# Six feed-forward passes of 512 tokens with attention spread over their weight-tile slots, in place of separate stages

## The edit

The first stage stays. After it come six passes of 512 tokens (two for the rest of the first feed-forward, four for the second), each of 132 slots. A slot is one weight tile and 16 matmuls of 512 columns, in two halves of eight. Passes 0 to 3 carry one quarter of attention each, as 129 steps spread over the slots: values and projections of keys and all queries (steps 0 to 28), scores to values product (29 to 96), output product (97 to 128). A step is split in two, and its parts stand ahead of the halves of the slot and between them. Feed-forward has PSUM banks 0 to 3, scores and rotary permutation 4 and 5, all transposes bank 6, and values, projections, value products and outputs bank 7. ACT takes tanh in place of the sigmoid. The weight tiles have six buffers instead of eight, all weights of attention share two. Casts of the attention weights move to the end of the first stage and the start of pass 0. The core of the diff:

```diff
+NV8 = 6
+PASSES = 6
+SLOTS = 132
+STEP_B, STEP_C, STEPS = 29, 97, 129
...
+    def slot_of(p, e):
+        s0 = 17 if p == 0 else 0
+        return s0 + e * (SLOTS - s0) // STEPS
+    STEPS_AT = [[[e for e in range(STEPS) if slot_of(p, e) == s] for s in range(SLOTS)]
+                for p in range(4)] + [[[] for s in range(SLOTS)] for p in range(2)]
+    LN_JOBS = [[(16 + k, 1 + 3 * k) for k in range(4)] + [(20 + k, 104 + 3 * k) for k in range(4)],
+               [(24 + k, 3 + 3 * k) for k in range(8)], [(32 + k, 3 + 3 * k) for k in range(8)],
+               [(40 + k, 3 + 3 * k) for k in range(4)], [(44 + k, 3 + 3 * k) for k in range(4)], []]
...
+    HQ_JOB = (16, 20, 24, 32)
+    HT_JOB = (8, 12, 28, 36, 40, 44)
...
+    def acc_free(pe, qt, kind, k):
+
+        if kind == "V" and k > 0:
+            pe.wait_ge(s_ve, qt * 8 + k)
+        elif kind == "V" and qt > 0:
+            pe.wait_ge(s_ores, qt * 32)
+        elif kind == "V":
+            pe.wait_ge(s_resid, 32)
+        elif kind == "P" and k == 0:
+            pe.wait_ge(s_ve, qt * 8 + 8)
+        elif kind == "P" and k <= NKV:
+            pe.wait_ge(s_kst, qt * 4 + k)
+        elif kind == "P":
+            pe.wait_ge(s_qst, qt * 16 + k - NKV)
+        elif kind == "AV" and k == 0:
+            pe.wait_ge(s_qst, qt * 16 + 16)
+        elif kind == "AV":
+            pe.wait_ge(s_oe, qt * 32 + k)
+        elif kind == "O" and k == 0:
+            pe.wait_ge(s_oe, qt * 32 + 32)
+        elif kind == "O":
+            pe.wait_ge(s_ores, qt * 32 + k)
...
-    def pe_ffn(pe, ph):
-        pe.wait_ge(s_ht, 16 * 8 * ph)
-        for ft in range(FC):
-            w8_wait(pe, w8_x1(ph, ft))
-            if ft >= 1:
-                pe.wait_ge(s_sg, ph * FC + ft)
-            elif ph == 2:
-                pe.wait_ge(s_ores, 128)
-            else:
-                pe.wait_ge(s_resid, ph * 32)
-            pe_up(pe, w8_x1(ph, ft), 0, s_x1)
-            w8_wait(pe, w8_x2(ph, ft))
-            if ft >= 1:
-                pe.wait_ge(s_hid, ph * FC + ft)
-            pe_up(pe, w8_x2(ph, ft), 1, s_x2)
-            n = ln_at(ft, 2, LN_BASE[ph]) if LN_BASE[ph] else None
-            if n is not None:
-                ln_transpose(pe, n)
-        pe_down(pe, ph)
+    def pe_ffn_half(pe, p, s, half):
+        v = p * SLOTS + s
+        W = v8(v)
+        if half == 0:
+            pe.wait_ge(s_w8[(v + 4) % NV8], 16 * (v // NV8 + 1))
+        if s < 2 * FC:
+            ft, second = divmod(s, 2)
+            b = 2 * second + ft % 2
+            if half == 0:
+                if s == 0:
+                    pe.wait_ge(s_ht, 64 * (p + 1))
+                if ft >= 2:
+                    pe.wait_ge(s_hid if second else s_sg, FC * (p + 1) + ft - 1)
+                elif p == 0:
+                    pe.wait_ge(s_resid, 24 + b + 1)
+                else:
+                    pe.wait_ge(s_resid, 32 + (p - 1) * 16 + 12 + b + 1)
+            for k in range(8 * half, 8 * half + 8):
+                ins = pe.matmul(bank(b), W[:, k * P:(k + 1) * P], HT4[:, 0:4, k, :],
+                                start=(k == 0), stop=(k == DC - 1))
+            if half == 1:
+                ins.then_inc(s_x2 if second else s_x1, 1)
+        else:
+            dc, q = divmod(s - 2 * FC, QUADS)
+            if dc == 0 and half == 0:
+                pe.wait_ge(s_hid, FC * (p + 1) + 4 * q + (4 if q < QUADS - 1 else 4))
+            for t in (2 * half, 2 * half + 1):
+                if q == 0 and dc == 0:
+                    pe.wait_ge(s_hid if t > 1 else s_sg, FC * (p + 1) + 43 + t % 2)
+                elif q == 0:
+                    pe.wait_ge(s_resid, 32 + p * 16 + (dc - 1) * 4 + t + 1)
+                for f in range(4):
+                    k = q * 4 + f
+                    ins = pe.matmul(bank(t), HIDP[:, k * 512 + t * P:k * 512 + (t + 1) * P],
+                                    W[:, f * 512:(f + 1) * 512],
+                                    start=(k == 0), stop=(k == FC - 1))
+                if q == QUADS - 1:
+                    ins.then_inc(s_y, 1)
+                elif t == 3:
+                    ins.then_inc(s_w3u, 1)
...
+    def pe_transpose_p(pe, qt, m, gi):
+        j = qt * 4 + m % 4
+        if gi >= n_groups(j):
+            return
+        G = tr_p[qt, m] + gi
+        pe.wait_ge(s_asc, asc_after[qt, m] - n_groups(j) + gi + 1)
+        pe.wait_ge(s_trE, G)
+        for k in range(8 * gi, min(8 * gi + 8, j + 1)):
+            ins = pe.transpose(TRP[:, (k - 8 * gi) * P:(k - 8 * gi + 1) * P],
+                               pb(qt * 64 + m, k * P, (k + 1) * P), idn[:])
+        ins.then_inc(s_tr, 1)
+    def pe_step_a(pe, qt, e):
+        if NKV + 4 < e < STEP_B:
+            pe_perm(pe, qt, e - 9)
+        elif STEP_B <= e < STEP_C:
+            i = e - STEP_B
+            if i >= LAG + 2 and (i - LAG - 1) % 2 == 1:
+                pe_av(pe, qt, (i - LAG - 1) // 2)
+            if LAG <= i < 64 + LAG:
+                pe_transpose_p(pe, qt, i - LAG, 0)
+            if i < 64:
+                pe_scores(pe, qt, i, (0, 1))
+    def pe_step_b(pe, qt, e):
+        if e < 8:
+            pe_v(pe, qt, e)
+        elif e < 28:
+            pe_proj(pe, qt, e - 8)
+        elif STEP_B <= e < STEP_C:
+            i = e - STEP_B
+            if LAG <= i < 64 + LAG:
+                pe_transpose_p(pe, qt, i - LAG, 1)
+            if i < 64:
+                pe_scores(pe, qt, i, (2, 3))
+        elif e >= STEP_C:
+            pe_o(pe, qt, e - STEP_C)
+    def pe_pass(pe, p):
+        for s in range(SLOTS):
+            steps = STEPS_AT[p][s]
+            n = LN_AT[p].get(s - 2)
+            if n is not None:
+                ln_transpose(pe, n, (0,))
+            if steps:
+                pe_step_a(pe, p, steps[0])
+            pe_ffn_half(pe, p, s, 0)
+            if n is not None:
+                ln_transpose(pe, n, (1,))
+            if steps:
+                pe_step_b(pe, p, steps[0])
+            for e in steps[1:]:
+                pe_step_a(pe, p, e)
+            pe_ffn_half(pe, p, s, 1)
+            for e in steps[1:]:
+                pe_step_b(pe, p, e)
...
-    def act_ffn(act, ph):
-        for ft in range(FC):
-            act_sigmoid(act, ph, ft, 0)
-            if LN_BASE[ph]:
-                n = ln_at(ft, 0, LN_BASE[ph])
-                if n is not None:
-                    ln_sqrt(act, n)
-                n = ln_at(ft, 3, LN_BASE[ph])
-                if n is not None:
-                    ln_evict(act, n)
+    def act_tanh(act, p, ft):
+        act.wait_ge(s_x1, FC * (p + 1) + ft + 1)
+        if ft < 2:
+            act.wait_ge(s_resid, 32 + p * 16 - 3 + ft + 1)
+        else:
+            act.wait_ge(s_hid, FC * (p + 1) + ft - 1)
+        act.activation(out=XI[:, (ft % 2) * 512:(ft % 2 + 1) * 512], in_=bank(ft % 2),
+                       func=AF.Tanh, scale=-0.5).then_inc(s_sg, 1)
...
+    def act_pt(act, qt, m, gi):
+        j = qt * 4 + m % 4
+        if gi >= n_groups(j):
+            return
+        G = tr_p[qt, m] + gi
+        bn = min(8, j + 1 - 8 * gi)
+        act.wait_ge(s_tr, G + 1)
+        if m >= 2:
+            act.wait_ge(s_av, qt * 32 + m // 2)
+        act.activation(out=PT3[:, 8 * gi:8 * gi + bn, (m % 2) * P:(m % 2 + 1) * P],
+                       in_=TRP[:, 0:bn * P], func=AF.Copy).then_inc(s_trE, 1)
+    def act_step(act, qt, e):
+        if e < 8:
+            act_v(act, qt, e)
+        elif e < 28:
+            act_stage(act, qt, e - 8)
+        elif STEP_B <= e < STEP_C:
+            i = e - STEP_B
+            if i >= LAG + 2 and (i - LAG - 1) % 2 == 1:
+                act_av(act, qt, (i - LAG - 1) // 2)
+            if LAG <= i < 64 + LAG:
+                act_pt(act, qt, i - LAG, 0)
+            if 1 <= i <= 64:
+                act_exp(act, qt, i - 1)
+            if LAG <= i < 64 + LAG:
+                act_pt(act, qt, i - LAG, 1)
+    def act_pass(act, p):
+        for s in range(SLOTS):
+            if s < 2 * FC and s % 2 == 1:
+                act_tanh(act, p, s // 2)
+            if s - 2 in LN_AT[p]:
+                ln_evict(act, LN_AT[p][s - 2])
+            for e in STEPS_AT[p][s]:
+                act_step(act, p, e)
+            if s in LN_AT[p]:
+                ln_sqrt(act, LN_AT[p][s])
...
+    def dve_hid_pass(dve, p, ft):
+        dve.wait_ge(s_x2, FC * (p + 1) + ft + 1)
+        dve.wait_ge(s_sg, FC * (p + 1) + ft + 1)
+        dve.scalar_tensor_tensor(out=HIDP[:, ft * 512:(ft + 1) * 512],
+                                 in0=XI[:, (ft % 2) * 512:(ft % 2 + 1) * 512], scalar=1.0,
+                                 in1=bank(2 + ft % 2), op0=ALU.add, op1=ALU.mult).then_inc(s_hid, 1)
+    def dve_step(dve, qt, e):
+        if 9 <= e < STEP_B:
+            dve_rope(dve, qt, e - 9)
+        elif STEP_B <= e < STEP_C:
+            i = e - STEP_B
+            if 2 <= i < 66:
+                dve_recip(dve, qt, i - 2)
+            if i < 64:
+                dve_scores(dve, qt, i)
+        elif e >= STEP_C:
```

(200 more changed lines are left out.)

870 lines of the change are left out of this document (272 added, 598 removed).

## The program it belongs to

```python
def ffn(x, w1, w2, w3):                     # weights rounded to -1, 0, 1 by their mean magnitude
    x1, x2 = x @ quantize(w1).T, x @ quantize(w2).T
    return (sigmoid(x1) * x2) @ quantize(w3).T
x = x + 0.5 * ffn(layernorm(x), w1, w2, w3)
x = x + attention(layernorm(x), Wq, Wk, Wv, Wo)     # rotary embedding, causal softmax
x = x + 0.5 * ffn(layernorm(x), w1, w2, w3)
```

## The kernel as it stood

| | |
|---|---|
| Time, median of 3 runs | 5705.26 us (5193.66 to 5891.62) |
| Profiled execution, its own time | 5199.02 us |
| Its span on the slowest core | 5197.5 us |
| PE busy in the span | 4749.8 us (91%) |
| DVE, ACT, POOL busy | 1620.7, 1308.1, 626.7 us |
| Spans of the 8 cores | 5182.4 to 5197.5 us, granted clock 0.985 to 0.987 |

### One profiled run, no edit

How to read it: one execution, slowest core, us unless ns; L and a number is a source line. 1 busy time by engine, 2 the same in 40 slices (tenths; PEclk the granted TensorE clock), 3 DMA queues, 4 the chain that set the end, 5 groups by cost and what they waited for, 6 DMA issues and landing times.

```text
span 5197.5 us, 70081 instructions; the slowest of 8 cores (5182.4 to 5197.5 us)
## 1 busy us (share of the span) xinstructions
PE 4749.8 (91%) x25814; PEld 2405.5 (46%) x25814; DVE 1620.7 (31%) x2817; ACT 1308.1 (25%) x1790; POOL 626.7 (12%) x898
## 2 busy tenths in 40 slices
PE   0599989999999999779899888799999999999999
PEld 0244434444444444436566555544444444444444
DVE  1455667541111000345667566111110000000000
ACT  5543331001111000355667678011110000000000
POOL 0000111110000000113344444100000000000000
PEclk9999999999999999989999999899999999999999
DMA  8999999754343234233524223411112321111132
GB/s 283 312 335 310 332 334 315 237 189 110 92 102 98 61 106 146 82 132 125 177 91 148 87 86 114 149 59 62 63 55 80 103 96 39 39 39 39 43 106 77
DMA packets 199053, 708.29 MB, mean 136 GB/s; under 512 B 26496, under 2 KB 42880, under 8 KB 154752
## 3 DMA queue, kind: packets, MB, share of 16 engines
q1 hardware_dynamic: 161856, 576.89, 34.5%
q0 software_dynamic: 36864, 126.91, 7.4%
HBM read 618.76 MB, written 126.88 MB: 143 GB/s over the span
## 4 chain that ended last, share of the span: by engine, by line
PE 80%; DMA 9%; issue 4%; DVE 4%; ACT 1%; SPq 0%; POOL 0%; DVEq 0%; ACTq 0%; POOLq 0%
PE PS L456 42%; PE PS L476 23%; PE PS L556 5%; PE PS L575 3%; DMA RING<-w1t 2%; PE PS L604 2%; DMA RING<-w2t 2%; DMA RING<-w3t 2%; PE PS L666 2%; PE PS L624 1%; DMA X2D<-TXO 1%; DVE stats L390 1%; DVE SB L966 1%; DMA LX<-X1D 1%; DMA RES<-w1t 1%
## 5 line engine op out<-in xcount | busy, mean ns | idle before, releaser
L456 PE MATMUL PS<-HT,W 128*128 128x512 bf16 x11264 | 2450.8, 380 | 41.0 <-DVE HID L839 29.8
L456 PEld LDWEIGHTS PS<-HT,W 128*128 128x128 fp8e4 x11264 | 1102.8, 98 | 1377.3 <-issue 66.1
L476 PE MATMUL PS<-W,HID 128*128 128x512 fp8e4 x5632 | 1216.2, 379 | 7.1 <-DVE HID L839 7.1
L476 PEld LDWEIGHTS PS<-W,HID 128*128 128x128 bf16 x5632 | 550.7, 98 | 672.5 <-issue 8.9
L839 DVE TENSOR_TENSOR HID<-HID,PS 128x1024 bf16<-128x1024 bf16 x176 | 214.6, 1219 | 1637.0 <-PE PS L456 1637.0
L692 ACT ACTIVATE HID<-PS 128x1024 bf16<-128x1024 f32 x176 | 180.2, 1024 | 1885.1 <-PE PS L456 1884.8
L1069 POOL TENSOR_SCALAR PB<-PB,rsum 128x1024 bf16<-128x1024 bf16 (+7 forms) x384 | 329.9, 865 | 759.6 <-DVE rsum L953 759.0
L849 DVE SCALAR_TENSOR_TENSOR XO<-PS,XI 128x512 f32<-128x512 f32 x128 | 88.5, 691 | 922.6 <-PE PS L476 922.6
L783 ACT ACTIVATE PT<-PS 128x1024 bf16<-128x1024 bf16 (+7 forms) x384 | 283.6, 773 | 169.9 <-PE PS L604 168.6
L796 ACT ACTIVATE PB<-SB,mxn 128x128 bf16<-128x128 f32 (+15 forms) x256 | 308.5, 1205 | 3.0 <-DVE rsum L953 2.0
L556 PE MATMUL PS<-HQ,WQR 128*128 128x512 bf16 x1280 | 302.0, 391 | 2.6 <-DMA WQR<-AWQ 1.5
(11 more groups left out here) (62 smaller groups left out, 1988.3 us busy)
## 6 DMA issues: line engine op xcount, KB each, us to landing
RING<-w2t SPq DMA_DIRECT2D x88, 1024.0 KB, 11.3
RING<-w3t SPq DMA_DIRECT2D x88, 1024.0 KB, 11.7
RING<-w1t SPq DMA_DIRECT2D x66, 1024.0 KB, 10.6
W<-Q1D SPq DMA_DIRECT2D x132, 256.0 KB, 2.8
W<-Q2D SPq DMA_DIRECT2D x132, 256.0 KB, 2.7
W<-Q3D SPq DMA_DIRECT2D x132, 256.0 KB, 2.8
OWR<-AWO SPq DMA_DIRECT2D x32, 1024.0 KB, 6.4
WQR<-AWQ SPq DMA_DIRECT2D x64, 512.0 KB, 3.6
```

The lines of the kernel that those rows point to most:

```text
L456: ins = pe.matmul(bank(2 * pair + t), w8(w)[:, k * P:(k + 1) * P], HT4[:, 4 * t:4 * t + 4, k, :], start=(k == 0), stop=(k == DC - 1))
L476: ins = pe.matmul(bank(t), HID[:, k * HALF + t * P:k * HALF + (t + 1) * P], w8(w8_y(ph, dc, q))[:, f * 512:(f + 1) * 512], start=(k == 0), ...
```

## Expected

After its first stage TensorE was taken to bind the kernel, except in attention. First stage 1163, feed-forward 2752 and attention 1000 give 4915 us; with 65 us for what stays, 4980 us, faster by 4%, range 4900 to 5100 us.

## Measured

Change in run time: -4.0%.

The change makes the kernel faster by 4%: the fastest executions took 4993.78 us against 5193.66 us, and the ratio is 0.9604 with a 95% interval of 0.9559 to 0.9649. The profiled execution of the changed kernel took 5188.02 us, on cores 0 to 3; cores 4 to 7 took 4982.9 to 4991.9 us at a granted clock of 0.99, and core 7 (4989.7 us) is the one read here.

What follows compares the result with a forecast made beforehand.

Steps and rivals of the forecast that it cites:

- most of the 214 us: TensorE's idle time in the old attention stage (1264 us long), forecast to be mostly covered by feed-forward matmuls between attention steps.
- the clock's term: In attention, the low granted clock of 0.95 would go with the idle time: 1050 x 0.95, about 1000 us.
- Room: Eight feed-forward matmuls between two attention steps, 1.7 us, outlast an exponential of 1.2 us or a transpose eviction of 0.8 us.
- ScalarE's total busy time: 752 us busy in attention, with four passes of some 700 us for it, so ScalarE shouldn't bind.
- First stage, unchanged: The stage ahead of the six passes was put into the sum at 1163 us, as before the change.
- the 65 us for what stays: Added to 4915 us for layer norms, the single transpose bank, the single accumulator in the fourth quarter and the last stores.
- the argument on DMA: Weight tiles are read twice as often, but the DMA share of 0.20 in the last stage leaves room.
- the layer norms' distance: Layer norms three slots (10 us) apart at the start of pass 0, part of the 65 us that stays.
- the single transpose bank: One bank for transposes, part of the 65 us; in the slower case half of 384 evictions exposed, about 5330 us.
- the heavy fourth quarter: Attention's last quarter, where the single transpose bank and single accumulator were counted within the 65 us.
- the sum's first terms: 1163 us for the unchanged first stage and 2752 us for feed-forward with its layer norms.

## Review

### Why the prediction was right and where it was wrong

**The main cause: every wait of attention now has a block of feed-forward matmuls in front of it.** Between the end of the first stage and the end of the kernel TensorE's idle time fell from 232 us to 95 us, and inside attention from 214 us to next to nothing (17 us idle in the last 2990 us). With attention's steps put together in one slot per pass, and all else as in the changed kernel, the kernel took 5880 us with 556 us idle in those four slots. With two attention steps in each slot, so that one side of each half step has no matmuls behind it, it took 5240 us, no gain at all. The prediction said that most of the 214 us would be covered by blocks of 1.7 us that are longer than a 0.8 us eviction or a 1.2 us exponential. That was right.

**The rest of the gain is 75 us of shorter busy time, about half of it the clock.** The prediction took 50 us for the granted clock, 0.95 in the old attention stage and 1.00 elsewhere, and so 1000 us of busy time for attention. Taking the old feed-forward stages' 2752 us from the 3727 us after leaves 975 us. Counted from matmul start to matmul start, the lower of the two clock levels (1.2 GHz, for 123 of the 1264 us) cost the old attention stage 46 us; behind the first stage it cost 48 us before and 12 us after. So the clock's term was right in size. With the steps in one slot the clock fell to between 0.80 and 0.95 and cost 178 us. The other part of the 75 us is how the profile draws a wait: a block of four matmuls shows 1.03 us where four at 216 ns are 0.86, so some 0.16 us of each wait behind a block counts as busy, and goes when the wait goes. In all, waiting fell by 173 us and the clock's cost by 36 us, while the matmuls themselves need 3708 us in both kernels.

**Room: right in result, not in reasoning.** The prediction compared 1.7 us with the mean duration of one instruction. What has to fit is the chain: in the fourth quarter an eviction of 1024 columns (1.02 us) can stand behind an exponential (up to 2 us) on ScalarE. One step a slot hides it, with 0.7 us to spare at the place read. With the same matmuls per step as in the 5240 us run, but in blocks of four behind each half step, 5158 us was reached: waiting ahead of the permutations of staged projections went from about 100 to 24 us, but transposes and value products still waited 115 us. So the place and the length of each block decide. ScalarE's total busy time, which the prediction went by, doesn't tell: it is about 1340 us in all these runs, 23% to 27% of the span.

**"First stage, unchanged" and the 65 us for what stays: wrong in their place, near in their sum.** The step that failed in the mechanism is the argument on DMA. The prediction looked at a DMA share of 0.20 in the last stage and concluded that there is room for weight tiles that are read twice as often. For these that held: PE waited for none of them behind the first stage. But it had no term for the 40 casts of the attention weights, which the diff moves from the second stage, where they were hidden at a share of 0.38, to the end of the first and the start of pass 0. There three of the four loads for the first layer norms took 11 to 23 us instead of 6, and TensorE stood 70 us in 263 us, at a clock of 0.88. Without the casts the kernel took 4923 us instead of 4993, the idle time there was 16 us, and the first stage's last product took 304 us instead of 319. The suspects that were named, the layer norms' distance, the single transpose bank and the heavy fourth quarter, cost little: with the norms at the same distance 54 of the 70 us went with the casts, and the fourth quarter's window is idle 3 of 800 us. That 65 us for the wrong suspects came near the 70 us of the casts is luck.

**The forecast number and its range.** 4980 us was the forecast of an execution like the one profiled before, and 4993.78 us, 4.0% faster, is what such an execution took. As a forecast of the median it failed: the median of four executions is 5474 us, outside 4900 to 5100. The step that failed is the sum's first terms: 1163 and 2752 us came from one profile, of 5197.5 us, at a granted clock of 0.99 to 1.00 in these stages, while the table already had a median of 5705 us, and a lower clock there was put at nothing. What the runs showed in its place: in four of six executions of the changed kernel one die or both had less, and the same kernel took 5137 to 5187 us on cores at 0.95 and 5844 to 5873 us on cores at 0.82, against 4973 to 4995 us at 0.99. Why the clock is lower in those executions stays open.

The Trainium skill's page "Perfetto Trace Analysis", section "Optimization Strategy", says that where a kernel has regimes with different most-contended engines, interleaving the regimes may help. Here TensorE is the busiest engine in both (1049.73 of 1264 us in the old attention stage, ScalarE 751.98), so what the interleaving filled are TensorE's own waits, and the runs add a condition: 4993 us with one step a slot, 5240 us with two.

### What to carry to other kernels

When two stages are merged on an in-order engine, give every link from producer to consumer a block of independent work at least as long as the whole chain behind it (other engine's queue, its instruction, the signal back), and check each place where two links touch; the same total of cover in the wrong places cost 80 us here (5240 us against 5158). Then look at what else the merge moved: transfers that were free in a quiet stage can land where a short chain of loads is waited for, and cost 70 us. Forecast the measured quantity from all times of before, not from the one that has a profile.

### What the runs showed of the hardware

Single buffers cost next to nothing when they are given distance. The changed kernel has one bank for all transposes and one for all other sums of attention, where the kernel before had two and three, and waits about 6 us for the steps of attention in all. With all steps of a quarter in one slot TensorE waited 302 us for these two banks: 180 us ahead of transposes, 104 us ahead of output products and 18 us ahead of value projections.

Transfers issued by GpSimd and by SyncE slow one another: beside the casts three of four 1 MB loads, whose median is 5.9 us, took 11.5, 22.9 and 14.2 us. While they ran the share of the DMA engines was 0.97 to 1.01, and GpSimd's queue had half of it or more. The fourth load ran beside no GpSimd transfer and took 6.7 us, and without the casts the same four took 4.8 to 8.5 us. The Trainium skill's page "DMA: Bandwidth & Descriptors", section "Issuing engines are not separate DMA queues", says that transfers of all issuing engines run on the same 16 DMA engines and interleave; the trace agrees, as the loads recovered when the casts were left out (share 0.43, 16 us idle).
